# A bf16 copy of the expert weights is written to DRAM during the attention phases and read in the expert phase

## The chip, the cores and the metric

The program runs on all 8 cores of one Trainium2 chip. The batch has 8 sequences and each core computes one of them, with its own copy of all weights; the cores don't exchange anything. The metric is the time in device microseconds of the slowest core, from start to end of the program.

## What is computed

One transformer layer on x of 2048 tokens by 2048 features per core: layer norm, attention with an added memory term, layer norm, and a mixture of eight experts (two per token, but computed for all tokens and weighted by `combine`) plus a shared expert.

```python
x = x + attn(layernorm(x))        # 32 query heads of 64, 8 key/value heads, softmax over 2048 tokens
#   attn: q,k,v = x@Wq.T, x@Wk.T, x@Wv.T ; softmax(q k^T / 8) v * (1-w)
#         + w * (elu(q) @ memory) / (elu(q) @ memory_norm)
# mixture:
for e in range(8):
    out = silu(x @ gate_w[e]) * (x @ up_w[e]) @ down_w[e]     # 2048x1408, 2048x1408, 1408x2048
    acc = acc + combine[:, e] * out
shared = silu(x @ s_gate_w + s_gate_b) * (x @ s_up_w + s_up_b) @ s_down_w + s_down_b   # 2816 wide
x = x + acc + shared
```

All inputs, the weights too, arrive in DRAM as float32. The matmuls run on bf16.

## The kernel before

The kernel is written with explicit semaphores. There is one block, and each engine (TensorE, VectorE, ScalarE, GpSimd, and the sync engine SP, which only issues DMAs) works through its own list of instructions in the order in which the Python code emits them. A wait in such a list holds everything that stands behind it in the same list. `EngProxy` (line 64 on) records every compute operation of VectorE, ScalarE and GpSimd at line 70, so the profile shows these by their tiles.

The work is in four parts. `barrier` (line 227), at which all five engines meet, stands behind the prologue, behind phase A and behind phase B.

**Prologue** (`emit_prologue`). GpSimd makes a bf16 copy of Wq in DRAM: sixteen times, it loads 128 x 2048 elements of float32 into the bf16 tile `stage` (the DMA converts, line 263), waits until they have landed, writes the tile to `wq_scr` (line 267) and waits for that. It never has a load and a store in flight together.

**Phase A** (`emit_phase_a`, four blocks of 512 tokens). SP waits until VectorE and ScalarE have done the block before and loads the block of x into `xblk` with four DMAs (line 431). Layer norm makes `xln1T`; TensorE makes keys and values of the block (lines 482 and 492). GpSimd waits for `xln1T` and writes it to `xln1T_scr` with four DMAs (line 518); after its few loads of Wk and Wv in the first block that is all that GpSimd has to do in this phase.

**Phase B** (`emit_phase_b`, four blocks). SP loads `xblk` and `xln1T` again (lines 544, 549). GpSimd feeds Wq through two tiles `wq_kc0` and `wq_kc1`, 32 loads in turn (line 571), while TensorE computes the queries (line 593, the "Q projection"). Then come elu, the memory term, and 16 pairs of heads in a pipeline (`_emit_slot`): TensorE computes scores (line 797), ScalarE the exponentials (`probs_e`, `probs_o`), TensorE the product with the values (line 748), VectorE normalises. For the odd head of each pair the result `tmp2b` sits in the wrong partitions, so GpSimd adds it into `xblk` by an accumulating DMA (line 852). There is one `tmp2b`: VectorE's copy into `rzB_sb` ahead of the `tmp2b` of one pair waits for the accumulating DMA of the pair before (semaphore `s_acc`, counted as `acc16`). At the block's end GpSimd writes `xblk` to `x2_scr` (line 650).

**Phase C** (`emit_phase_c`, four strips of 512 tokens). SP loads the strip into `acc` (line 877), then come layer norm, the router, and `_emit_expert` ten times (eight experts and two halves of the shared one). Each expert is three runs of 176 matmuls of 512 columns: gate (line 1076), up (line 1124) and down (line 1196). The weights go through two tiles of 2048 x 1408, `slot0` and `slot1`. GpSimd issues their loads, four converting DMAs each: gate (line 1016) when the up run of the expert before has released the slot, up (line 1101) when the gate run begins, down (line 1136) when the gate run has ended. So one load is in flight at a time, next to one run of matmuls. All ten experts are loaded again in each of the four strips.

Of the kernel before, what the change touches and what calls it, by code (L numbers as in the profile page):

```python
# [6 lines left out]
BF16 = mybir.dt.bfloat16  # L7
# [4 lines left out]
P = 128  # L12
D = 2048
S = 2048
NCH = 16
# [6 lines left out]
IFF = 1408  # L22
ICH = 11
NEXP = 10
# [26 lines left out]
def bump(c, nm, k=1):  # L51
    setattr(c, nm + "_n", getattr(c, nm + "_n") + k)
    return getattr(c, nm + "_n")
# [24 lines left out]
def build_program(taps=(), phases=("P", "A", "B", "C")):  # L78
    nc = bass.Bass("TRN2", target_bir_lowering=False)
    c = Ctx()  # L80
# [25 lines left out]
    c.xln1T_scr = nc.dram_tensor("xln1T_scr", [P, NCH, S], BF16, kind="Internal").ap()  # L106
    c.wq_scr = nc.dram_tensor("wq_scr", [P, NCH, D], BF16, kind="Internal").ap()
    c.x2_scr = nc.dram_tensor("x2_scr", [P, NCH, S], F32, kind="Internal").ap()

    c.psA = nc.alloc_psum_tensor("psA", [P, 1536], F32)  # L110
    c.psB = nc.alloc_psum_tensor("psB", [P, 1536], F32)
# [86 lines left out]
    c.stage1 = pr.sb("stage1", [P, D], BF16)  # L198

    for nm in ("s_x", "s_wm", "s_wg", "s_wu", "s_wd", "s_wq0", "s_wq1",  # L200
               "s_sc", "s_acc", "s_o",
               "s_pe", "s_dv", "s_ac", "s_gp", "s_bar"):
        setattr(c, nm, nc.alloc_semaphore(nm))
        setattr(c, nm + "_n", 0)
    c.u_pe_end = 0
    c.tap_list = []

    with nc.Block() as bigblk:
        if "P" in phases:
# [17 lines left out]
def barrier(c, bigblk):  # L227
    tgt = c.s_bar_n + 5
    for name in ("tensor", "vector", "scalar", "gpsimd", "sync"):
        def body(eng, _t=tgt):  # L230
            eng.nop().then_inc(c.s_bar, 1)
            eng.wait_ge(c.s_bar, _t)
        getattr(bigblk, name)(body)
    c.s_bar_n = tgt

# [179 lines left out]
def emit_phase_a(c, bigblk, blki):  # L417
    nc = c.nc
    scol = blki * BLK

    bk = bigblk
    if True:
# [13 lines left out]
        x_ready = c.s_x_n  # L436
# [32 lines left out]
    bk2 = bigblk  # L469
    if True:  # L470
        pe0 = c.s_pe_n

        @bk2.tensor
        def _(t):
            t.wait_ge(c.s_dv, xln_done)
            t.wait_ge(c.s_wm, wv_ready)
            for dkc in range(4):
                ps = (c.psA[:, 0:512], c.psA[:, 512:1024])[dkc % 2]
                if dkc >= 2:
                    t.wait_ge(c.s_dv, xln_done + dkc - 1)  # L480
                for kc in range(NCH):
                    ins = t.matmul(ps, c.wkT_sb[:, 512 * kc + 128 * dkc:512 * kc + 128 * (dkc + 1)],
                                   c.xln1T[:, 512 * kc:512 * (kc + 1)],
                                   start=(kc == 0), stop=(kc == NCH - 1))
                ins.then_inc(c.s_pe, 1)
                bump(c, "s_pe")
            for tc4 in range(4):
                ps = (c.psA[:, 1024:1536], c.psB[:, 0:512])[tc4 % 2]
                if tc4 >= 2:
                    t.wait_ge(c.s_dv, xln_done + 4 + tc4 - 1)  # L490
                for kc in range(NCH):
                    ins = t.matmul(ps, c.xln1T[:, 512 * kc + 128 * tc4:512 * kc + 128 * (tc4 + 1)],
                                   c.wvT_sb[:, 512 * kc:512 * (kc + 1)],
                                   start=(kc == 0), stop=(kc == NCH - 1))
                ins.then_inc(c.s_pe, 1)
                bump(c, "s_pe")

        @bk2.vector
        def _(v):
            vp = EngProxy(c, v, "s_dv")  # L500
            for dkc in range(4):
                ps = (c.psA[:, 0:512], c.psA[:, 512:1024])[dkc % 2]
                v.wait_ge(c.s_pe, pe0 + dkc + 1)
                vp.tensor_copy(c.kT[:, S * dkc + scol:S * dkc + scol + BLK], ps)
            for tc4 in range(4):
                ps = (c.psA[:, 1024:1536], c.psB[:, 0:512])[tc4 % 2]
                tc = 4 * blki + tc4
                v.wait_ge(c.s_pe, pe0 + 4 + tc4 + 1)
                vp.tensor_copy(
                    c.v_aug[:, 520 * tc:520 * (tc + 1)].rearrange("p (h e) -> p h e", h=NH)[:, :, 0:DH],  # L510
                    ps.rearrange("p (h e) -> p h e", e=DH)
                )

        @bk2.gpsimd
        def _(g):
            g.wait_ge(c.s_dv, xln_done)
            for j in range(4):
                g.dma_start(
                    c.xln1T_scr[:, 4 * j:4 * j + 4, scol:scol + BLK],
                    c.xln1T[:, :].rearrange("p (c s) -> p c s", c=NCH)[:, 4 * j:4 * j + 4, :]  # L520
                ).then_inc(c.s_sc, 16)
        bump(c, "s_sc", 64)

def emit_phase_b(c, bigblk, blki):
    nc = c.nc
# [3 lines left out]
    if True:  # L531
# [26 lines left out]
        pe0 = c.s_pe_n  # L558
        dv0 = c.s_dv_n

        @bk.gpsimd
        def _(g):
            g.wait_ge(c.s_sc, sc_prev)
            for half in range(2):
                for kc in range(NCH):
                    idx = half * NCH + kc
                    buf = (c.wq_kc0, c.wq_kc1)[idx % 2]
                    sem = (c.s_wq0, c.s_wq1)[idx % 2]
                    if idx >= 2:
                        g.wait_ge(c.s_pe, pe0 + idx - 1)  # L570
                    g.dma_start(buf[:, :], c.wq_scr[:, kc, :]).then_inc(sem, 16)
# [28 lines left out]
        @bk.vector  # L600
        def _(v):
            vp = EngProxy(c, v, "s_dv")
            slices = [c.psA[:, 0:512], c.psA[:, 512:1024], c.psA[:, 1024:1536],
                      c.psB[:, 0:512], c.psB[:, 512:1024], c.psB[:, 1024:1536],
                      c.psC[:, :], c.psD[:, :]]
            for half in range(2):
                v.wait_ge(c.s_pe, pe0 + NCH * (half + 1))
                for j in range(8):
                    oc = half * 8 + j
                    vp.tensor_copy(c.qT[:, 512 * oc:512 * (oc + 1)], slices[j])  # L610

    bk2 = bigblk
    if True:
# [245 lines left out]
def emit_phase_c(c, bigblk, st):  # L859
# [4 lines left out]
    if True:  # L864
        o_prev = c.s_o_n
        dv_prev = c.s_dv_n
        gp_prev = c.s_gp_n
        sc_prev = c.s_sc_n

        @bk.sync  # L870
        def _(sy):
            sy.wait_ge(c.s_o, o_prev)
            sy.wait_ge(c.s_dv, dv_prev)
            sy.wait_ge(c.s_gp, gp_prev)
            sy.wait_ge(c.s_sc, sc_prev)
            for j in range(4):
                sy.dma_start(
                    c.acc[:, :].rearrange("p (c s) -> p c s", c=NCH)[:, 4 * j:4 * j + 4, :],
                    c.x2_scr[:, 4 * j:4 * j + 4, scol:scol + BLK]
                ).then_inc(c.s_x, 16)  # L880
        bump(c, "s_x", 64)
        x_ready = c.s_x_n

        vb, sb, tb = make_ln_bodies(
            c, c.acc, c.xln2T, (c.ctbf0, c.ctbf1, c.ctsq0, c.ctsq1, c.ctmp),
            pre_wait_v=lambda v: v.wait_ge(c.s_x, x_ready),
            pre_wait_s=lambda s: s.wait_ge(c.s_x, x_ready),
        )
        bk.vector(vb)
        bk.scalar(sb)  # L890
        bk.tensor(tb)
# [98 lines left out]
def _emit_expert(c, bigblk, st, e, comb_dv):  # L990
# [5 lines left out]
    sl_u = (c.slot0, c.slot1)[1 - par]  # L996
    sl_d = sl_g

    if not shared:
        gsrc = c.gate[e].rearrange("(c p) i -> p c i", p=P)  # L1000
        usrc = c.up[e].rearrange("(c p) i -> p c i", p=P)
        dsrc = c.down[e].rearrange("(c p) o -> p c o", p=P)
    else:
        gsrc = c.sgate.rearrange("(c p) i -> p c i", p=P)[:, :, half * IFF:(half + 1) * IFF]
        usrc = c.sup.rearrange("(c p) i -> p c i", p=P)[:, :, half * IFF:(half + 1) * IFF]
        dsrc = c.sdown[half * IFF:(half + 1) * IFF, :].rearrange("(c p) o -> p c o", p=P)

    bk = bigblk
    if True:
        gate_slot_free = c.u_pe_end  # L1010

        @bk.gpsimd
        def _(g):
            g.wait_ge(c.s_pe, gate_slot_free)
            for j in range(4):
                g.dma_start(
                    sl_g[:, :].rearrange("p (ch i) -> p ch i", i=IFF)[:, 4 * j:4 * j + 4, :],
                    gsrc[:, 4 * j:4 * j + 4, :]
                ).then_inc(c.s_wg, 16)
# [40 lines left out]
    if True:  # L1060
# [33 lines left out]
                    sp.activation(c.silu_g[:, 512 * ic:512 * (ic + 1)], pings[ic % 2],  # L1094
                                  AF.Silu)

        @bk2.gpsimd
        def _(g):
            g.wait_ge(c.s_pe, pe0)
            for j in range(4):  # L1100
                g.dma_start(
                    sl_u[:, :].rearrange("p (ch i) -> p ch i", i=IFF)[:, 4 * j:4 * j + 4, :],
                    usrc[:, 4 * j:4 * j + 4, :]
                ).then_inc(c.s_wu, 16)
# [6 lines left out]
    if True:  # L1111
# [17 lines left out]
                bump(c, "s_pe")  # L1129
        c.u_pe_end = c.s_pe_n  # L1130

        @bk3.gpsimd
        def _(g2):
            g2.wait_ge(c.s_pe, g_pe_end)
            for j in range(4):
                g2.dma_start(
                    sl_d[:, :].rearrange("p (ch o) -> p ch o", o=D)[:, 3 * j:min(3 * j + 3, ICH), :],
                    dsrc[:, 3 * j:min(3 * j + 3, ICH), :]
                ).then_inc(c.s_wd, 16)
# [144 lines left out]
```

## Time and profile before

| | us |
|---|---|
| the two timed runs | 9686.46 and 9844.89, median 9765.68 |
| the profiled execution, slowest core | 8820.77 |
| its span, first to last instruction | 8819.2 |
| spans of the eight cores | 8784.5 to 8819.2 |
| phase A, from the first load of x to the barrier | 160 to 593 |
| phase B | 593 to 3404 |
| phase C | 3404 to 8819 |

Times in rows are microseconds from the start of the span, unless they are marked ns. PE is TensorE (PEld its weight loads), DVE VectorE, ACT ScalarE, POOL GpSimd, SP the sync engine. A row of the timeline gives start, duration, engine, line, operation, tiles (written <- read), the count, and in brackets how long the engine sat idle before it and what released it. The engines are idle for different reasons in different phases, so shares over the whole span say little, and the phases have to be read one by one. The profiled execution is 945 us, or 10%, shorter than the median of the timed ones.

### The profile page before, as it was taken

To read this page: it belongs to the slowest core of one execution; us is meant where nothing else is said; L and a number is where in the kernel's file an instruction comes from. 1 tells how busy PE (TensorE), PEld (TensorE's weight loads), DVE (VectorE), ACT (ScalarE), POOL (GpSimd) and SP (SyncE) were. 2 spreads that over 40 slices of the span, in tenths; PEclk is the share of its full clock that TensorE was granted. 3 is DMA by queue.
4 is the path that set the end of the run, shared out by engine and by line. 5 is a ranking of instruction groups with operands and counts; after the bars stand their busy time and mean duration, and the time that the engine had idled before them with its cause. 6 is when DMAs were issued, how large, how long until landed. Compare 5 with 4: busy or idle time off the path is not lost.

```text
span 8819.2 us, 76820 instructions; the slowest of 8 cores (8784.5 to 8819.2 us)
## 1 busy us (share of the span) xinstructions
PE 6696.2 (76%) x28224; PEld 2720.6 (31%) x28224; DVE 2088.8 (24%) x2666; ACT 1794.9 (20%) x2816; POOL 931.3 (11%) x1103
## 2 busy tenths in 40 slices
PE   2444764673674573899997799997799998699998
PEld 1111211121121121344442344443344443244443
DVE  0323332332341433111112211112211112211112
ACT  0101750770571473000000000000000000100000
POOL 1000000000001000111110111110111110111110
PEclk9677767677677675999998899998899999799999
DMA  5121012003003002788886688887588888588886
GB/s 117 57 98 46 5 56 74 4 6 125 3 5 126 2 6 67 126 137 143 146 142 132 111 142 141 141 148 144 99 138 144 144 141 161 85 144 138 142 147 125
DMA packets 312087, 894.74 MB, mean 101 GB/s; under 512 B 15270, under 2 KB 28070, under 8 KB 311719
## 3 DMA queue, kind: packets, MB, share of 16 engines
q0 software_dynamic: 269472, 814.30, 51.7%
q1 hardware_dynamic: 42250, 75.54, 2.5%
q8 instruction: 234, 3.83, 0.2%
q14 instruction: 131, 1.07, 0.0%
HBM read 1536.26 MB, written 50.33 MB: 180 GB/s over the span
## 4 chain that ended last, share of the span: by engine, by line
PE 64%; ACT 14%; DVE 8%; DMA 7%; issue 4%; SPq 1%; POOL 1%; ACTq 0%; DVEq 0%; POOLq 0%
PE psA L1076 18%; PE psB L1196 17%; PE psA L1124 9%; PE psB L1124 8%; ACT probs_e L70 6%; ACT probs_o L70 6%; DMA wq_kc<-wq_scr 3%; PE psC L748 2%; PE psB L806 1%; DVE rows L70 1%; ACT L70 1%; DMA stage<-wqT 1%; PE psA L797 1%; DVE tmpA L70 1%; DMA acc<-x_scr 1%
## 5 line engine op out<-in xcount | busy, mean ns | idle before, releaser
L1076 PE MATMUL psA<-xln2T,slot 128*128 128x512 bf16 x7040 | 1579.8, 388 | 49.4 <-DVE cbB L70 39.5
L1196 PE MATMUL psB<-h_sb,slot 128*128 128x512 bf16 x7040 | 1525.9, 379 | 84.2 <-POOL h_sb L70 75.6
L70 ACT ACT_TABLE_LOAD x134 | 171.9, 1283 | 5450.6 <-PE psA L1076 3181.7
L1076 PEld LDWEIGHTS psA<-xln2T,slot 128*128 128x128 bf16 x7040 | 698.7, 100 | 944.2 <-issue 154.5
L1196 PEld LDWEIGHTS psB<-h_sb,slot 128*128 128x128 bf16 x7040 | 686.0, 98 | 924.1 <-issue 102.8
L1124 PE MATMUL psA<-xln2T,slot 128*128 128x512 bf16 x3840 | 868.0, 379 | 0.0
L797 PE MATMUL psA<-qT,kT 64*128 64x512 bf16 x1536 | 499.9, 483 | 434.6 <-ACT probs_o L70 402.7
L1124 PE MATMUL psB<-xln2T,slot 128*128 128x512 bf16 x3200 | 723.3, 379 | 0.0
L70 DVE TENSOR_TENSOR acc<-psB,acc 128x512 f32<-128x512 f32 x640 | 442.7, 692 | 1167.1 <-PE psB L1196 1167.1
L70 ACT ACTIVATE probs_e<-psA 128x512 bf16<-128x512 f32 x1024 | 611.6, 597 | 93.2 <-PE psA L797 2.7
L70 DVE TENSOR_TENSOR h_sb<-silu_g,psA 128x512 bf16<-128x512 bf16 x192 | 132.0, 688 | 1845.9 <-PE psA L1124 1845.9
L1124 PEld LDWEIGHTS psA<-xln2T,slot 128*128 128x128 bf16 x3840 | 375.7, 98 | 453.1 <-issue 0.3
L70 POOL TENSOR_TENSOR h_sb<-h_sb,cbB 128x512 bf16<-128x512 bf16 x352 | 405.0, 1151 | 766.7 <-DVE h_sb L70 766.7
L1124 PEld LDWEIGHTS psB<-xln2T,slot 128*128 128x128 bf16 x3200 | 313.1, 98 | 377.6
L797 PEld LDWEIGHTS psA<-qT,kT 64*128 64x128 bf16 x1536 | 111.4, 97 | 938.6 <-issue 938.6
L70 ACT ACTIVATE silu_g<-psA 128x512 bf16<-128x512 f32 x352 | 210.2, 597 | 873.4 <-PE psA L1076 873.1
L748 PE MATMUL psC<-probs_e,v_aug 128*65 128x512 bf16 x1024 | 382.7, 515 | 5.8 <-ACT probs_e L70 5.8
L593 PE MATMUL psA<-xln1T,wq_kc 128*128 128x512 bf16 x384 | 119.5, 424 | 342.4 <-DMA xln1T<-xln1T_scr 162.6
L70 DVE RECIPROCAL rows<-psC 1x512 f32<-1x512 f32 x64 | 214.5, 3352 | 457.8 <-PE psC L748 452.2
L70 ACT ACTIVATE probs_o<-psA 128x512 bf16<-128x512 f32 x512 | 305.8, 597 | 48.3 <-ACT probs_e L70 1.5
L70 ACT ACTIVATE probs_o<-psB 128x512 bf16<-128x512 f32 x512 | 305.8, 597 | 48.2 <-ACT probs_e L70 1.5
L852 POOL DMA_DIRECT2D xblk<-tmp2b x64 | 52.1, 815 | 2171.4 <-DVE tmp2b L70 2119.7
(140 smaller groups left out, 4017.2 us busy)
## 6 DMA issues: line engine op xcount, KB each, us to landing
slot<-gate POOLq DMA_DIRECT2D x128, 1408.0 KB, 27.8
slot<-up POOLq DMA_DIRECT2D x128, 1408.0 KB, 25.1
slot<-down POOLq DMA_DIRECT2D x96, 1536.0 KB, 22.3
wq_kc<-wq_scr POOLq DMA_DIRECT2D x128, 512.0 KB, 3.8
slot<-sgate POOLq DMA_DIRECT2D x32, 1408.0 KB, 25.5
slot<-sup POOLq DMA_DIRECT2D x32, 1408.0 KB, 25.2
slot<-sdown POOLq DMA_DIRECT2D x24, 1536.0 KB, 22.6
xblk<-xT SPq DMA_DIRECT2D x32, 1024.0 KB
```

Of the source, the lines that this page charges most:

```text
L70: ins = fn(*a, **k)
L593: ins = t.matmul(slices[j], buf[:, 128 * oc:128 * (oc + 1)], c.xln1T[:, 512 * kc:512 * (kc + 1)], start=(kc == 0), stop=(kc == NCH - 1), s ...
L748: ins = t.matmul(bank[0:65, :], c.v_aug[:, 520 * tc + 65 * h:520 * tc + 65 * (h + 1)], pbuf[:, 512 * tc:512 * (tc + 1)], start=(tc == 0), ...
L797: ins = t.matmul(ps, c.kT[pb:pb + DH, S * kvc + 128 * tc:S * kvc + 128 * (tc + 1)], c.qT[pb:pb + DH, qcol:qcol + 512], start=True, stop=Tr ...
L806: t.matmul(c.psB[0:DH, 1024:1536], c.w1m_col[0:1, :], rz_o, start=True, stop=True).then_inc(c.s_pe, 1)
L852: g.dma_start(c.xblk[DH:P, 512 * oc:512 * (oc + 1)], c.tmp2b[0:DH, :], accum_op=ALU.add).then_inc(c.s_acc, 16)
L1076: ins = t.matmul(pings[ic % 2], sl_g[:, IFF * kc + 128 * ic:IFF * kc + 128 * (ic + 1)], c.xln2T[:, 512 * kc:512 * (kc + 1)], start=(kc == ...
L1124: ins = t.matmul(pings[ic % 2], sl_u[:, IFF * kc + 128 * ic:IFF * kc + 128 * (ic + 1)], c.xln2T[:, 512 * kc:512 * (kc + 1)], start=(kc == ...
L1196: ins = t.matmul(pings[och % 2], sl_d[:, D * ic + 128 * och:D * ic + 128 * (och + 1)], c.h_sb[:, 512 * ic:512 * (ic + 1)], start=(ic == 0) ...
```

## The change

The float32 expert weights are converted to bf16 once. Two new DRAM tensors hold the copy. `_conv_chunks` cuts all weights of phase C into 430 chunks of 128 rows: per expert 32 chunks that are 1408 wide (gate and up) and 11 that are 2048 wide (down). `emit_convert_batch` emits a stretch of them. GpSimd loads a chunk with conversion into `wq_kc0` or `wq_kc1` in turn and SP writes it out; before GpSimd loads a chunk it waits for the write of the chunk two before. Phase A emits 40 chunks at the end of each of its four blocks, phase B 68 chunks behind the Q projection of blocks 0, 1 and 2 and the remaining 66 in block 3. In phase C all weight loads read the bf16 copy, and SP issues them instead of GpSimd; their waits and their tiles are those of before. The first strip waits for all conversions.

```diff
+    c.gu_scr = nc.dram_tensor("gu_scr", [P, 320, IFF], BF16, kind="Internal").ap()
+    c.dn_scr = nc.dram_tensor("dn_scr", [P, 110, D], BF16, kind="Internal").ap()
...
+def emit_convert_batch(c, bigblk, lo, hi, pe_gate=None):
...
+    def gb(g):
+        for i, (srcap, dstap, width) in enumerate(chunks):
+            idx = lo + i
+            par = idx % 2
+            sem_w = (c.s_cv0w, c.s_cv1w)[par]
+            stage = (c.wq_kc0, c.wq_kc1)[par]
+            if pe_gate is not None and i < 2:
+                g.wait_ge(c.s_pe, pe_gate)
+            k = idx // 2
+            if k > 0:
+                g.wait_ge(sem_w, 16 * k)
+            g.dma_start(stage[:, 0:width], srcap).then_inc((c.s_cv0r, c.s_cv1r)[par], 16)
...
+    def sy(s):
+        for i, (srcap, dstap, width) in enumerate(chunks):
...
+            s.wait_ge((c.s_cv0r, c.s_cv1r)[par], 16 * (idx // 2 + 1))
+            s.dma_start(dstap, stage[:, 0:width]).then_inc((c.s_cv0w, c.s_cv1w)[par], 16)
...
@@ emit_phase_a, behind the store of xln1T
+    nconv = 40
+    emit_convert_batch(c, bigblk, c.conv_cursor, c.conv_cursor + nconv)
...
@@ emit_phase_b, GpSimd, ahead of the loads of Wq
             g.wait_ge(c.s_sc, sc_prev)
+            g.wait_ge(c.s_cv0w, cv0w_prev)
+            g.wait_ge(c.s_cv1w, cv1w_prev)
...
@@ emit_phase_b, behind the Q projection
+    q_pe_end = c.s_pe_n
+    nconv = 68 if blki < 3 else (len(c.conv_chunks) - c.conv_cursor - 68 * 0)
...
+    emit_convert_batch(c, bigblk, c.conv_cursor, c.conv_cursor + nconv,
+                       pe_gate=q_pe_end)
...
@@ _emit_expert
+    gsrc = c.gu_scr[:, 32 * e:32 * e + 16, :]
+    usrc = c.gu_scr[:, 32 * e + 16:32 * e + 32, :]
+    dsrc = c.dn_scr[:, 11 * e:11 * e + 11, :]
...
-        @bk.gpsimd
-        def _(g):
-            g.wait_ge(c.s_pe, gate_slot_free)
+        @bk.sync
+        def _(sy):
+            sy.wait_ge(c.s_cv0w, cv_done[0])
+            sy.wait_ge(c.s_cv1w, cv_done[1])
+            sy.wait_ge(c.s_pe, gate_slot_free)
             for j in range(4):
-                g.dma_start(
+                sy.dma_start(
...
```

The loads of up and down move from GpSimd's list to SP's in the same way.

## Rows read from the trace of the kernel before

**Rows 1.** The page: busy time by engine, then DMA by 40 slices.

```profile
PE 6696.2 (76%) x28224; PEld 2720.6 (31%) x28224; DVE 2088.8 (24%) x2666; ACT 1794.9 (20%) x2816; POOL 931.3 (11%) x1103
...
DMA  5121012003003002788886688887588888588886
```

**Rows 2.** Busy time by phase (A, B, C); last columns: granted clock, DMA share, GB/s.

```profile
160.00:593.00 433.00, 200.43 (x656) 66.83 (x656) 150.96 (x244) 50.44 (x76) 18.44 (x25) 0.73 0.24 69
593.00:3404.00 2811.00, 1698.26 (x5728) 511.28 (x5728) 936.40 (x785) 1344.23 (x2148) 131.57 (x207) 0.72 0.14 41
3404.00:8819.00 5415.00, 4769.70 (x21712) 2114.89 (x21712) 993.02 (x1628) 397.26 (x588) 762.26 (x834) 0.94 0.78 135
```

**Rows 3.** Chain that ended last, in order of time, around one expert.

```profile
4005.11 38.16 PE psB L1196 x176
4048.19 39.60 PE psA L1076 x176
...
4171.22 39.53 PE psA L1076 x176
```

**Rows 4.** Busy time in three stretches of one expert; last columns as in rows 2.

```profile
4054.00:4069.00 15.00, 15.00 (x71) 6.82 (x70) 0.00 (x0) 3.66 (x6) 0.00 (x0) 1.00 1.05 163
4075.00:4081.00 6.00, 6.00 (x30) 2.70 (x28) 0.00 (x0) 0.60 (x1) 0.00 (x0) 1.00 1.09 213
4085.00:4090.00 5.00, 5.00 (x24) 2.24 (x23) 0.00 (x0) 0.69 (x2) 1.66 (x3) 1.00 0.01 3
```

**Rows 5.** Timeline of POOL in the prologue: one full cycle of load and store.

```profile
150.37 0.54 POOL L267 DMA_DIRECT2D wq_scr<-stage  x1 [5.32 <-DMA stage<-wqT]
154.13 0.53 POOL L263 DMA_DIRECT2D stage<-wqT  x1 [3.23 <-DMA wq_scr<-stage]
160.00 0.54 POOL L267 DMA_DIRECT2D wq_scr<-stage  x1 [5.35 <-DMA stage<-wqT]
```

**Rows 6.** DMA issues: count, KB on the bf16 side, median us to landing.

```profile
stage<-wqT POOLq DMA_DIRECT2D x16, 512.0 KB, 5.3
wq_scr<-stage POOLq DMA_DIRECT2D x16, 512.0 KB, 3.0
...
xblk<-tmp2b POOLq DMA_DIRECT2D x64, 128.0 KB, 2.7
```

**Rows 7.** Chain that ended last, in order of time: the end of a strip.

```profile
4780.88 11.62 DMA outT<-acc
```

**Rows 8.** Timelines of POOL, SP and DVE in phase A, blocks 0 and 1.

```profile
244.67 3.00 POOL L518 DMA_DIRECT2D xln1T_scr<-xln1T  x4 [72.31 <-DVE xln1T L70]
...
352.44 2.98 POOL L518 DMA_DIRECT2D xln1T_scr<-xln1T  x4 [104.77 <-DVE xln1T L70]
...
275.28 3.26 SPq L431 DMA_DIRECT2D xblk<-xT  x4
...
292.37 0.96 DVE L70 CAST tbf<-xblk 128x512 bf16<-128x512 f32 x2 [17.21 <-DMA xblk<-xT]
```

**Rows 9.** Timelines of PE, POOL and DVE in phase B, block 0.

```profile
729.80 0.48 PE L593 MATMUL psC<-xln1T,wq_kc 128*128 128x512 bf16 x1
...
899.45 0.87 POOL L852 DMA_DIRECT2D xblk<-tmp2b  x1 [173.82 <-DVE tmp2b L70]
925.30 0.83 POOL L852 DMA_DIRECT2D xblk<-tmp2b  x1 [24.98 <-DVE tmp2b L70]
...
923.27 0.68 DVE L70 COPY rzB_sb<-psB 64x512 f32<-64x512 f32 x1 [6.50 <-PE psB L806]
```

**Rows 10.** Chain that ended last, in order of time: the load of `acc`, first two strips.

```profile
3418.66 46.11 DMA acc<-x_scr
...
4794.29 12.42 DMA acc<-x_scr
```

**Rows 11.** Timelines of POOL and DVE at the start of phase C.

```profile
3404.76 3.01 POOL L1016 DMA_DIRECT2D slot<-gate  x4
...
3464.93 0.96 DVE L70 CAST ctbf<-acc 128x512 bf16<-128x512 f32 x2 [67.07 <-DMA acc<-x_scr]
```

## What the change will do to the time: the prediction

> **What bounds the kernel now.** I read the page first. Over the whole span no engine is full and the DMA share changes from slice to slice: near nothing in the attention phases, 8 tenths in the expert phase [rows 1]. So I read the busy time by phase. In phases A and B the DMAs are at 0.24 and 0.14 of their time. In phase C TensorE is busy for 4770 of 5415 us, and the DMAs for 0.78 of it [rows 2]. That invites the thought that phase C waits for weights. The chain of work that ended last says otherwise: around one expert it is made of three runs of 176 matmuls, and the next expert starts 4171.22 - 4048.19 = 123.0 us after this one [rows 3]. Three runs at 38.16 us are 114.5 us of it; the rest is a slow first run and the short chain that spreads `combine` over the partitions. No weight load stands in that chain. The stretches of one expert show why: the DMAs work flat out (163 GB/s into the tiles, at other times 213), and then nothing moves for 5 us, at 3 GB/s, while TensorE goes on [rows 4]. So each load ends some 5 us before the run beside it, and phase C is bound by its matmuls. The margin is thin, but in this execution it isn't used up.
>
> **Phase C after the change.** Half the bytes are read from DRAM and the loads get shorter. Every one of them is hidden already, so its price in the sum is nothing: the cover is the matmul run beside it, 38 us against some 33. On SP the loads stand behind the strip's load of `acc`, where on GpSimd they stood free; the gate weights of a strip's first expert thus start after it. That load takes 12.4 us [rows 10] and layer norm and router come before the first expert, so this is hidden too. One thing is gained. In the first strip the gate load (float32) is issued at 3404.76, ahead of the load of `acc`, which then takes 46.11 us instead of 12.42, and VectorE starts at 3464.93 [rows 10, 11]. With the order turned round I expect 46.1 - 12.4 = 34 us less, once. GpSimd loses the issue of 12 DMAs per expert; it was never the one waited for at length.
>
> **What one converted chunk costs.** GpSimd's load and SP's store use two tiles, and a load waits for the store of the chunk two before. So a tile's cycle is load, then store, and two cycles run side by side: the pace is half the cycle. The prologue does the same with 2048-wide chunks: load 0.53 + 5.35 us, store 0.54 + 3.23 us, 9.6 us per cycle [rows 5], so 4.8 us per chunk with two in flight. The 1408-wide chunk puts 352 KB into the tile. Between the 128 KB and 512 KB rows (2.7 and 5.3 us to landing) I interpolate 2.7 + 2.6 x 224/384 = 4.2 us for its load, plus 0.5 us of issue, and between 2.7 and 3.0 us, with the wait for a semaphore, 3.1 us for its store [rows 6]: 7.8 us per cycle, 3.9 us per chunk. With 320 narrow and 110 wide chunks the mean is (320 x 3.9 + 110 x 4.8)/430 = 4.13 us.
>
> Bounds: no pace can be better than the DMAs' own time. At 163 GB/s for the load [rows 4] and 361 GB/s for the store (4.19 MB in 11.62 us [rows 7]) a narrow chunk takes 2.2 + 1.0 = 3.2 us and a wide one 3.2 + 1.45 = 4.65, mean 3.57. From above: every chunk at the full 4.8 us. The first is the pace of a partner core that streams too; at 213 GB/s it would be 2.7 and 3.9, mean 3.0, which I keep for a rival. I take 4.13: half of a measured cycle is nearest to what the code does.
>
> A rule weighed against this: the Trainium skill, "DMA: Bandwidth & Descriptors", section "Anatomy of one DMA", gives about 2.0 us plus the bytes over 436 GB/s for a DMA from GpSimd. By it, as an estimate, the wide cycle would be 4.4 + 3.2 = 7.6 us and the narrow one 6.5 us, mean pace 3.4 us, and the whole change would cost some 320 us less than by the row. The row has 9.6 us for the wide cycle, so the measurement decides.
>
> **Phase A.** `xln1T` is ready at 244.67, SP issues the next load of x at 275.28 when keys and values are done, and VectorE starts on it at 292.37; the period is 352.44 - 244.67 = 107.8 us [rows 8]. In the changed code 40 stores stand ahead of the next load of x in SP's list, and each waits for its load. So from `xln1T` ready to the next load of x it takes 3 us (four stores of `xln1T`) plus 40 chunks, instead of 30.6 us. Nothing hides the rest: layer norm of the next block needs x, and TensorE and VectorE have only those 31 us of work beside the conversions. Behind the fourth block stands the barrier, in which SP and GpSimd take part, so it costs the same. The 160 chunks are 127 narrow and 33 wide: 127 x 3.9 + 33 x 4.8 = 654 us; less 4 x 27.6 = 110 us that are covered, **+544 us**. Bounds: 561 - 110 = +451, 768 - 110 = +658.
>
> **Phase B.** The 68 chunks start when the Q projection ends, 730.3 [rows 9]. Elu, memory term and the first scores run beside them. But all of them stand ahead of the accumulating DMAs in GpSimd's list. The first of these is issued at 899.45, and VectorE needs it landed for its copy at 923.27, 193 us after the end of the Q projection [rows 9]. The conversions take 68 x 4.13 = 281 us, and issue and landing of that DMA 0.9 + 2.7 us [rows 6, 9]. So VectorE's copy comes at 730.3 + 281 + 3.5 = 1014.8 instead of 923.3, 91.5 us late; scores of the pair after next wait for `tmp2b` and ScalarE, the bound of this pipeline, stops. After that accumulations follow at their pace of 25.9 us and nothing is caught up. Three blocks at 91 and the last (66 chunks) at 83: **+357 us**. Bounds with 3.57 and 4.8 us: +206 and +538. SP's other work in this phase is the next block's loads, a whole block later. The wait that GpSimd has ahead of the Wq loads in block 0 is for the last store of phase A, 3 us beside the load of x.
>
> **Sum.** 544 + 357 - 34 = +867 us. On the profiled execution, 8820.8, that is 9688 us. The median of the timed runs stands 945 us above that execution, so the change is put on it: 9765.7 + 867 = 10633, say 10630. That is only right if what makes the timed runs longer stays as it is. This trace can't show it. The likeliest is a lower granted clock for TensorE in phase C, where it was 0.94 here: all 21120 matmuls of phase C stand on the path, 40 experts x 114.5 us = 4580 us, and a clock lower by 17% makes 945 us of them. The change doesn't touch that. The Trainium skill, "TensorE: Matmul & The Clock Gate", section "What's actually happening" and the notes behind it, describes a peak-current limiter that sets a whole die to 13/16 of the clock; as an estimate that is 4580 x 3/13 = 1057 us, and no row here shows it.
>
> **Rivals.**
> 1. The load and the store overlap better, up to the DMAs' own time at 213 GB/s. Phase A costs 127 x 2.7 + 33 x 3.9 - 110 = 361, phase B 68 x 3.0 - 189.5 = 14.5 in three blocks and 8.5 in the last, 52 in all, phase C gives 34: +380, 10150 us. For it: in phases A and B the DMAs are idle, and so mostly is the partner core. Against it: a small DMA's time is mostly waiting, as 2.7 us for 128 KB shows [rows 6].
> 2. The timed runs are longer because there the weight loads outlast the runs beside them: 945/120 = 7.9 us per run of 176 matmuls, a load of some 46 us instead of 33. Then bf16 sources give it all back: 9766 - 945 + 867 = 9688, within 2% of before; and if the change otherwise costs less than 750 us (my bounds give 623 to 1162) it is faster by over 2%, down to 9766 - 945 + 380 = 9200. This is the way to the other side. For it: the margin of 5 us [rows 4]. Against it: all eight cores stream in the profiled execution too, and the list of waits has no wait of TensorE for a weight load in it.
> 3. Conversions slower than 4.8 us per chunk, because store and load queue behind each other on the same DMA engines or GpSimd writes descriptors more slowly beside VectorE's work in phase B. At 5.5 us: 880 - 110 = 770 in A, 4 x 182 = 728 in B, +1460, 11230 us.
>
> **How the numbers follow.** Conversions exposed at the pace of the prologue's cycle (3.6 to 4.8 us a chunk), timed runs otherwise as before: 0.70, with a range of its own from 9766 + 451 + 206 - 34 = 10389 to 9766 + 658 + 538 - 34 = 10928. Rival 1: 0.10. Rival 2: 0.14, of it 0.08 within 2% and 0.06 faster. Rival 3: 0.06. To hold eight in ten the range takes in the first case and rival 1 with their bounds: 10130 to 10930. 2%, some 195 us, is about what a measurement of this kernel can tell from no change. Slower by more than that: 0.70 + 0.10 + 0.06 = 0.86; the same 0.08; faster 0.06.
>
> **What would show it.** In phase A the period of the stores to `xln1T_scr` grows from 108 to about 245 us, and the long wait is VectorE's for x. In phase B the first accumulating DMA is issued near 1010 - 730 = 280 us after the Q projection, and ScalarE has a hole of some 90 us in the third pair. In phase C the experts keep their 123 us at the same clock, the DMA share falls well below 0.78, and the load of `acc` in the first strip takes 12 us. It is wrong if a chunk's pace lies outside 3.6 to 4.8 us, if the pairs don't wait for the accumulation, or if experts get much shorter than before.

## The result

The kernel became slower. In undisturbed runs it takes 1.1416 times as long as before (95% interval 1.1305 to 1.1527); the profiled executions are 10041.7 us after and 8820.8 us before, +1221 us. The medians of all timed runs are 10175.4 us (11 runs, 10034.9 to 11117.2) and 9754.7 us (10 runs, 8826.6 to 9869.5); they lie only 4.3% apart because in 8 of the 10 runs of before, but in only 5 of the 11 after, some cores had a clearly lower granted TensorE clock, and the others, the undisturbed runs, are the ones compared below. My sum was +867 us. On the footing of the ratio the time would be 1.1416 x 9755 = 11136 us, beyond my range of 10130 to 10930. That the median of after, 10175.4, lies in that range is luck. The direction and the place of the loss were right, the size was 29% too small.

Busy time by phase in the changed kernel: the columns are those of the table of before, and the phases are cut at the same events (first load of x, first load of Wq, last store of `xblk`).

```profile
157.00:1272.00 1115.00, 195.60 (x644) 66.11 (x656) 151.01 (x244) 50.42 (x76) 103.33 (x185) 0.59 0.61 140
1272.00:4644.00 3372.00, 1694.97 (x5700) 510.84 (x5728) 936.14 (x784) 1343.72 (x2148) 274.30 (x475) 0.68 0.41 99
4644.00:10040.00 5396.00, 4740.56 (x21284) 2113.49 (x21712) 992.67 (x1628) 397.18 (x588) 408.26 (x356) 0.94 0.34 136
```

Against [rows 2] phase A grew by 682 us (1115 against 433), phase B by 563 (3372 against 2809, cut at the first of the four stores), and phase C lost 21 (5396 against 5417). TensorE, VectorE and ScalarE are busy about as long as before in each phase. In phase C the DMA share fell from 0.78 to 0.34 and TensorE didn't notice.

These rows compare core 1 of before with core 6 of after, the slowest of each. Cores of one execution differ by up to 27 us in phase C, so here are the means over all eight cores, in us, cut at the same events, for the runs that are compared phase by phase:

| kernel | phase A | phase B | phase C |
|---|---|---|---|
| before | 431 | 2804 | 5415 |
| changed | 1108 | 3373 | 5378 |
| conversions alone | 1112 | 3375 | 5409 |
| before, gate load behind `acc` | 432 | 2816 | 5381 |

By these means phase A grew by 677 us, phase B by 569, and phase C lost 37.

The page's chain, by engine and line, and its row of DMA by slices:

```profile
PE 52%; DMA 26%; ACT 10%; issue 5%; DVE 5%; SPq 1%; POOL 1%; ACTq 0%; DVEq 0%; POOLq 0%
PE psA L1160 16%; PE psB L1280 15%; PE psA L1208 8%; PE psB L1208 7%; ACT probs_e L70 4%; ACT probs_o L70 4%; DMA gu_scr<-wq_kc 4%; DMA wq_kc<-up 4%; DMA wq_kc<-gate 4%; DMA wq_kc<-down 3%; DMA wq_kc<-wq_scr 2%; DMA dn_scr<-wq_kc 2%; PE psC L823 2%; PE psB L881 1%; DMA wq_kc<-sgate 1%
...
DMA  5666567037226505701333332333323333233333
```

The conversions themselves (`wq_kc<-up`, `gu_scr<-wq_kc` and so on) stand in the chain of what ended last: they are not beside the work but on its path. The DMA row shows them as 5 to 7 tenths where [rows 1] has almost nothing.

**Phase A in rows.** Timelines of POOL, SP and DVE in the changed kernel, around the first batch:

```profile
242.01 3.00 POOL L576 DMA_DIRECT2D xln1T_scr<-xln1T  x4 [72.97 <-DVE xln1T L70]
245.00 1.13 POOL L279 DMA_DIRECT2D wq_kc<-gate  x2
256.89 0.53 POOL L279 DMA_DIRECT2D wq_kc<-gate  x1 [10.76 <-DMA gu_scr<-wq_kc]
258.37 0.53 POOL L279 DMA_DIRECT2D wq_kc<-gate  x1 [0.95 <-DMA gu_scr<-wq_kc]
266.40 0.53 POOL L279 DMA_DIRECT2D wq_kc<-gate  x1 [7.50 <-DMA gu_scr<-wq_kc]
267.84 0.53 POOL L279 DMA_DIRECT2D wq_kc<-gate  x1 [0.91 <-DMA gu_scr<-wq_kc]
...
519.49 3.02 POOL L576 DMA_DIRECT2D xln1T_scr<-xln1T  x4 [83.97 <-DVE xln1T L70]
...
443.76 3.56 SPq L489 DMA_DIRECT2D xblk<-xT  x4
...
459.38 0.95 DVE L70 CAST tbf<-xblk 128x512 bf16<-128x512 f32 x2 [187.75 <-DMA xblk<-xT]
```

SP's load of x goes out at 443.76, behind the 40 stores; VectorE has waited 188 us for it; the period is 277.5 us where it was 107.8 [rows 8]. The loads go out in pairs, 1.5 us apart, and then GpSimd waits some 7.5 us for the pair's stores: the two tiles run in lockstep. A tile's cycle is 266.40 - 256.89 = 9.5 us.

**Phase B in rows.** The second pair of block 0; the Q projection ended at 1407.5:

```profile
1732.42 0.88 POOL L927 DMA_DIRECT2D xblk<-tmp2b  x1
1741.74 0.83 POOL L927 DMA_DIRECT2D xblk<-tmp2b  x1 [8.44 <-DVE tmp2b L70]
...
1739.71 0.68 DVE L70 COPY rzB_sb<-psB 64x512 f32<-64x512 f32 x1 [148.27 <-DMA xblk<-tmp2b]
```

The first accumulating DMA is issued 325 us after the Q projection, the 68th chunk just ahead of it, and VectorE waits 148 us for it where it waited 6.5 [rows 9]. Four such holes stand in the list of waits, 580 us.

**What a chunk's DMAs took.** DMA issues of the changed kernel; the last columns are KB on the bf16 side and median us to landing:

```profile
slot<-gu_scr SPq DMA_DIRECT2D x320, 1408.0 KB, 11.5
...
gu_scr<-wq_kc SPq DMA_DIRECT2D x320, 352.0 KB, 2.6
...
dn_scr<-wq_kc SPq DMA_DIRECT2D x110, 512.0 KB, 3.5
wq_kc<-gate POOLq DMA_DIRECT2D x128, 352.0 KB, 5.8
wq_kc<-up POOLq DMA_DIRECT2D x128, 352.0 KB, 5.7
wq_kc<-down POOLq DMA_DIRECT2D x88, 512.0 KB, 7.0
```

A narrow load (1408 wide) takes 5.8 us, not the 4.2 that I interpolated, and a wide one (2048 wide) 7.0 where the prologue's single one takes 5.3 [rows 6].

### The profile page after: what moved, and what is told of

It reads as the page before. It is cut to its first block, busy times and chain, and to the rows that moved or that the text cites. A ratio compares the mean times of both kernels' runs of the same rounds, so it can differ in the third digit from the quotient of the medians.

```text
span 10040.2 us, 78172 instructions; the slowest of 8 cores (9984.4 to 10040.2 us)
## 1 busy us (share of the span) xinstructions
PE 6658.9 (66%) x27756; PEld 2718.0 (27%) x28224; DVE 2088.3 (21%) x2666; ACT 1794.3 (18%) x2816; POOL 805.0 (8%) x1053
## 4 chain that ended last, share of the span: by engine, by line
PE 52%; DMA 26%; ACT 10%; issue 5%; DVE 5%; SPq 1%; POOL 1%; ACTq 0%; DVEq 0%; POOLq 0%
PE psA L1160 16%; PE psB L1280 15%; PE psA L1208 8%; PE psB L1208 7%; ACT probs_e L70 4%; ACT probs_o L70 4%; DMA gu_scr<-wq_kc 4%; DMA wq_kc<-up 4%; DMA wq_kc<-gate 4%; DMA wq_kc<-down 3%; DMA wq_kc<-wq_scr 2%; DMA dn_scr<-wq_kc 2%; PE psC L823 2%; PE psB L881 1%; DMA wq_kc<-sgate 1%
## 5 line engine op out<-in xcount | busy, mean ns | idle before, releaser
L456 PE MATMUL psC<-tbf,ones_col_bf 128*1 128x512 bf16 x64 | 40.1, 627 | 701.2 <-DVE tbf L70 701.2
L70 DVE COPY rzB_sb<-psB 64x512 f32<-64x512 f32 x128 | 87.4, 683 | 1150.4 <-DMA xblk<-tmp2b 579.6
## 6 DMA issues: line engine op xcount, KB each, us to landing
slot<-gu_scr SPq DMA_DIRECT2D x320, 1408.0 KB, 11.5
```

Of the source, the lines that this page charges most:

```text
L70: ins = fn(*a, **k)
L456: t.matmul(c.psC[0:1, :], c.ones_col_bf[:, 0:1], tbf[ch % 2][:, :], start=(ch == 0), stop=(ch == NCH - 1)).then_inc(c.s_pe, 1)
```

## The experiments

Seven kernels were run. Sizes of phases are cut as above. The first four ask where the loss is and what sets the pace of a chunk; the last three what is left when the loss is taken away. The edits are shown shortened, as they would read in the changed kernel. In fact all but the last of these kernels emit the chunks with `emit_conv(c, bigblk, n, tiles)`, which emits the next n chunks, loads on GpSimd and stores on SP, with the waits of `emit_convert_batch` and with numbers and tiles as parameters. The first of them has the numbers of the changed kernel, and its phases A and B are as long (means above).

### Conversions alone, phase C as before

```diff
-    gsrc = c.gu_scr[:, 32 * e:32 * e + 16, :]
+    gsrc = c.gate[e].rearrange("(c p) i -> p c i", p=P)
...
-        @bk.sync
-        def _(sy):
-            sy.wait_ge(c.s_pe, gate_slot_free)
+        @bk.gpsimd
+        def _(g):
+            g.wait_ge(c.s_pe, gate_slot_free)
```

> The conversions as in the changed kernel; phase C reads the float32 weights through GpSimd as before (the bf16 copy is written and not used). Theory: the whole cost is in phases A and B and the bf16 source gives phase C only the shorter load of acc in the first strip. Then phase C is 5417 us long as before, against 5396 in the changed kernel, and the profiled execution is 10040 + 21 = about 10060 us. Rival: the new source and its queue gave back more in phase C than the two traces show (loads that were late in some executions); then phase C is longer than 5450 us and the whole above 10100.

Measured: 10073.2 us, busy time by phase:

```profile
160.00:1282.00 1122.00, 199.08 (x656) 66.74 (x656) 151.02 (x244) 50.45 (x76) 103.70 (x186) 0.59 0.61 139
1282.00:4665.00 3383.00, 1698.97 (x5728) 510.02 (x5728) 936.46 (x784) 1344.22 (x2148) 272.85 (x475) 0.68 0.41 99
4665.00:10071.00 5406.00, 4769.43 (x21712) 2114.43 (x21712) 992.13 (x1628) 397.31 (x588) 764.51 (x836) 0.94 0.76 136
```

The whole loss is there with only the conversions made. In phase C the DMA share is 0.76 again. Over all cores phase C is 31 us longer than in the changed kernel (5409 against 5378). The load of `acc` in the first strip accounts for nearly all of it: it takes 38 to 47 us on the eight cores here and 12 to 17 us there. So taking away half of the bytes gives the forty experts next to nothing, and the rival, a late load that bf16 would cure, isn't seen.

### One tile in phase A

```diff
-            stage = (c.wq_kc0, c.wq_kc1)[par]
+            stage = c.wq_kc0                     # phase A only
```

> As the changed kernel, but phase A converts through one tile, so that a load and a store never overlap with another chunk's. It measures the cycle by itself. Theory 'two loads share': two loads in flight at once slow each other; alone a narrow chunk's cycle is the 7.8 us that I interpolated, and the period of a block in phase A is 3 + 32 x 7.8 + 8 x 9.6 + 77 = about 406 us. Rival 'the cycle is as long alone': my interpolation was wrong about a small converting load; a narrow cycle is 9.4 us alone too, and the period is about 3 + 32 x 9.4 + 8 x 11.5 + 77 = 473 us.

Measured: a period of 635.39 - 248.00 = 387.4 us. Timeline of POOL:

```profile
262.45 0.56 POOL L292 DMA_DIRECT2D wq_kc<-gate  x1 [10.89 <-DMA gu_scr<-wq_kc]
269.91 0.53 POOL L292 DMA_DIRECT2D wq_kc<-gate  x1 [6.90 <-DMA gu_scr<-wq_kc]
277.73 0.53 POOL L292 DMA_DIRECT2D wq_kc<-gate  x1 [7.29 <-DMA gu_scr<-wq_kc]
...
499.84 0.53 POOL L292 DMA_DIRECT2D wq_kc<-down  x1 [8.22 <-DMA dn_scr<-wq_kc]
508.66 0.53 POOL L292 DMA_DIRECT2D wq_kc<-down  x1 [8.30 <-DMA dn_scr<-wq_kc]
```

Alone, a narrow chunk's cycle is 277.73 - 262.45 over two, 7.6 us, and a wide one's 8.8 us; in phase A the median narrow load lands in 4.5 us. The period is 387, where I expected 406. My 7.8 us for the narrow cycle was right to 3%, in part by luck: its load was put at 4.2 us and takes 4.5, and what is left for the store and its wait is 2.6 us and not 3.1. My 9.6 for the wide cycle was a little long. With two tiles the narrow cycle is 9.5 us. So the theory "two loads share" holds, and the rival, that a cycle is as long alone, is out.

### Four tiles in phase A

```diff
-            stage = (c.wq_kc0, c.wq_kc1)[par]
+            stage = c.probs_o0[:, D * (idx % 4):D * (idx % 4 + 1)]   # phase A only, a semaphore pair each
```

> As the changed kernel, but phase A converts through four tiles instead of two. Theory 'latency': each tile's cycle stays 9.4 us, the pace halves to 2.4 us a chunk, and the period of a block in phase A falls from 277 to about 178 us. Rival 'throughput': the pace is already that of the DMAs; the period stays at 277 us. In between lies the bound that I worked out from rows, 3.0 to 3.57 us a chunk: a period of 200 to 223 us. From the two-tile trace I lean to the last, about 215 us.

Measured: a period of 479.96 - 246.98 = 233.0 us. In all these kernels a period is 3 + 40 chunks + 77 us, so the pace is (233.0 - 80.2)/40 = 3.8 us a chunk, against 4.9 with two tiles (277.5 us) and 7.7 with one (387.4 us). I had leaned to a period of 215 us. Busy time within the first batch, one tile, two tiles (the changed kernel) and four:

```profile
260.00:400.00 140.00, 17.40 (x81) 7.71 (x79) 4.16 (x6) 0.00 (x0) 10.08 (x19) 0.58 0.45 98
```

```profile
260.00:400.00 140.00, 10.72 (x49) 4.70 (x48) 2.78 (x4) 0.00 (x0) 15.34 (x29) 0.55 0.71 153
```

```profile
260.00:380.00 120.00, 15.81 (x74) 6.96 (x71) 3.47 (x5) 0.00 (x0) 16.92 (x32) 0.58 0.93 210
```

The DMA share goes 0.45, 0.71, 0.93, the bytes moved 98, 153, 210 GB/s. Doubling what is in flight gave 1.56 times the bytes the first time and 1.37 the second. Two tiles stand between the two regimes that I had treated as alternatives: neither twice the pace of one nor the DMAs' own. With four it is nearly the latter: my bound at 163 GB/s for this batch (32 narrow, 8 wide) is (32 x 3.2 + 8 x 4.65)/40 = 3.5 us. The single DMAs show the sharing. Median us to landing in phase A:

| tiles | narrow load | narrow store | wide load | wide store |
|---|---|---|---|---|
| one | 4.5 | 2.2 | 5.5 | 2.6 |
| two | 5.8 | 2.5 | 7.3 | 3.6 |
| four | 8.0 | 5.6 | 10.7 | 8.4 |

### Fewer conversions in phase B, more in phase A

```diff
-    nconv = 40
+    nconv = 70
...
-    nconv = 68 if blki < 3 else (len(c.conv_chunks) - c.conv_cursor - 68 * 0)
+    nconv = (38, 38, 37, 37)[blki]
```

> As the changed kernel, but only 38 or 37 chunks follow the Q projection in phase B (38 x 4.85 = 184 us, just less than the 193 us until VectorE needs the first accumulating DMA), and 70 stand in each block of phase A. Theory: phase B's cost is only what reaches beyond those 193 us, so phase B is 2809 us long again and the 148 us holes are gone; phase A's cost is linear, 4 x (70 x 4.93 - 27.6) = +1270 us; total about 8820 + 1270 - 21 = 10070 us. Rival: conversions in phase B cost by running beside the pipeline (contention), in proportion to their number; then phase B keeps about 38/68 of its 563 us, 315 us, and the total is near 10380.

Measured, busy time by phase:

```profile
160.00:1858.00 1698.00, 200.84 (x656) 66.92 (x656) 151.04 (x244) 50.54 (x76) 166.79 (x305) 0.56 0.67 149
1858.00:4686.00 2828.00, 1718.50 (x5728) 512.82 (x5728) 936.35 (x784) 1344.37 (x2148) 210.68 (x354) 0.71 0.34 84
4686.00:11116.00 6430.00, 5801.21 (x21712) 2354.38 (x21712) 992.86 (x1628) 397.44 (x588) 407.77 (x356) 0.77 0.28 114
```

Phase B is 2828 us long, 19 more than before, with 150 conversions in it: the holes are gone and the rival's 315 us aren't there. VectorE's copy in the second pair waits 6 us, for TensorE:

```profile
2188.20 0.68 DVE L76 COPY rzB_sb<-psB 64x512 f32<-64x512 f32 x1 [6.09 <-PE psB L884]
```

These rows are of core 3; four other cores have 2878 to 2890 us there, at a granted clock of 0.67 in place of 0.71, and on them, too, VectorE has no wait for the accumulating DMA. Phase A costs 1698 - 433 = 1265 us more than before; 1270 was expected. So both costs are only what reaches beyond the cover, 31 us in phase A and 193 us in phase B.

The total, 11117.7 us where 10070 was expected, says nothing of the placement: in this execution the granted clock in phase C was 0.77 and not 0.94, and phase C took 6430 us. But that shows something that I could only argue. Its chain, in order of time:

```profile
4964.63 48.59 PE psA L1162 x176
...
5028.53 4.20 PE psA L1210 x16
...
5112.01 48.36 PE psA L1162 x176
```

An expert takes 5112.01 - 4964.63 = 147.4 us instead of 123.0 [rows 3], and 16 matmuls mostly take 4.20 us instead of 3.45, at a granted clock of 0.81 (from 5031 to 5057). The weights here are bf16, land in 11.7 us, and no wait of TensorE for them is listed. 40 x 24.4 us = 976 us is just about what the timed runs of before had above its profiled execution, 945 us.

The Trainium skill, "TensorE: Matmul & The Clock Gate", section "Seeing it yourself", gives 13/16 of the clock for a peak-current limiter that holds a die while its cores run dense matmuls. The trace agrees with the ratio: 13/16 is 0.81, and 3.45/4.20 is 0.82. It doesn't agree that the limit is always there under this load: in the profiled execution of before all eight cores ran the experts of the first strip at 0.98 to 0.99.

### All conversions where they should be hidden

```diff
+    # phase A: behind the next load of x in SP's list, ahead of the store of xln1T in GpSimd's
+    emit_conv(c, bigblk, 12, (0, 1))
     xln_done = c.s_dv_n
...
+    # phase B: behind the Q projection
+    emit_conv(c, bigblk, (32, 32, 31, 31)[blki], (0, 1), pe_gate=q_pe_end)
...
         prev["acc16"] = bump(c, "s_acc", 16)
+        emit_conv(c, bigblk, 4, (0, 1))          # behind each accumulating DMA
```

> All 430 conversions, placed where they should be hidden. Phase A: 12 chunks per block that stand in SP's list behind the next load of x and in GpSimd's ahead of the store of xln1T (about 59 us beside a period of 108). Phase B: 32 or 31 chunks behind the Q projection (155 us of 193) and 4 behind each accumulating DMA of the pairs (4 x 4.9 = 20 us of 25.9). Theory: the change costs only what is exposed, so phases A and B return to within 40 us of before, phase C keeps 5396 us, and the time is that of before less 21 us plus that: 8800 to 8850 us undisturbed, ratio 0.997 to 1.003. Rival: the conversions cost by contention wherever they stand (the DMAs move the same bytes); then some hundreds of us remain, 9100 us and up.

Measured: ratio 1.0063 (1.0033 to 1.0092) over the undisturbed runs, 8886.0 and 8888.8 us; the profiled execution by phase:

```profile
160.00:599.00 439.00, 199.92 (x656) 66.67 (x656) 151.01 (x244) 50.42 (x76) 43.78 (x73) 0.73 0.64 156
599.00:3483.00 2884.00, 1696.72 (x5728) 510.64 (x5728) 936.24 (x784) 1344.23 (x2148) 341.42 (x588) 0.71 0.61 146
3483.00:8887.00 5404.00, 4773.41 (x21712) 2115.40 (x21712) 992.37 (x1628) 397.35 (x588) 407.30 (x355) 0.94 0.34 136
```

1221 us have shrunk to 68. All 430 chunks are converted, the DMA share of phases A and B is 0.64 and 0.61, and phase A is 6 us longer than before. The time is 36 us above what I expected: phases A and B were to return to within 40 us of before, and phase B alone is 75 us longer. The place is the end of each block. In POOL's timeline four chunks stand between the last accumulating DMA and the store of `xblk`, which so comes 14.4 us behind that DMA, where in the same block of before it came 3.3 us behind:

```profile
1288.68 0.87 POOL L930 DMA_DIRECT2D xblk<-tmp2b  x1 [6.71 <-DVE tmp2b L76]
1290.42 0.57 POOL L292 DMA_DIRECT2D wq_kc<-gate  x1 [0.87 <-DMA gu_scr<-wq_kc]
1292.55 0.53 POOL L292 DMA_DIRECT2D wq_kc<-gate  x1 [1.56 <-DMA gu_scr<-wq_kc]
1299.64 0.53 POOL L292 DMA_DIRECT2D wq_kc<-gate  x1 [6.56 <-DMA gu_scr<-wq_kc]
1301.13 0.53 POOL L292 DMA_DIRECT2D wq_kc<-gate  x1 [0.95 <-DMA gu_scr<-wq_kc]
1303.08 1.53 POOL L728 DMA_DIRECT2D x_scr<-xblk  x2 [1.43 <-issue]
```

### The same without conversions behind the last pair

```diff
-        emit_conv(c, bigblk, 4, (0, 1))
+        if cur is not None:
+            emit_conv(c, bigblk, 4, (0, 1))
...
-    emit_conv(c, bigblk, (32, 32, 31, 31)[blki], (0, 1), pe_gate=q_pe_end)
+    emit_conv(c, bigblk, (36, 36, 35, 35)[blki], (0, 1), pe_gate=q_pe_end)
```

> As the run with all conversions placed where they should be hidden, but none stands behind the accumulating DMA of the last pair, ahead of the block's store of xblk and of the next block's loads; the four go behind the Q projection instead (36 or 35 chunks, 36 x 4.95 = 178 us of 193). Theory: the 75 us that phase B still had too much there (2884 against 2809) are the four chunks at the end of each block, 4 x 19 us. Then phase B is 2815 us long or less, and the span about 8815 us, that of before less what the order of the loads gives in phase C. Rival: the conversions cost the pairs themselves by contention; then phase B stays near 2880 us.

Measured: 8818.1 us in its one undisturbed run; before took 8820.5 and 8829.3 on the same chip. The rows are of core 5 of the profiled execution, where the clock held; its span is 8810.2 us, and that of core 5 before was 8809.4:

```profile
593.00:3421.00 2828.00, 1688.31 (x5728) 508.19 (x5728) 936.80 (x785) 1344.37 (x2148) 340.41 (x587) 0.72 0.62 149
3421.00:8810.00 5389.00, 4767.65 (x21712) 2114.22 (x21712) 992.66 (x1628) 397.39 (x588) 407.97 (x356) 0.94 0.34 136
```

56 of the 75 us are gone, as the theory says, but 19 remain (I expected 6 or less). Not all of that need be conversions: the last run below converts nothing, its edit touches only phase C, and its phase B is 2816 us long in the mean of its cores, 12 more than before. Here the mean of cores 4 to 7 is 2828, and their phase C is 5378 us, as in the changed kernel. With the conversions as good as free the kernel is level with before. That is the whole worth of the change here: it can be hidden, and then next to nothing is left of it, because phase C never waited for the bytes that it saves.

### The kernel before, with the gate load of the first strip behind the load of `acc`

```diff
             g.wait_ge(c.s_pe, gate_slot_free)
+            if st == 0 and e == 0: g.wait_ge(c.s_x, c.s_x_n)      # acc has landed
```

> The kernel before, with one wait more: in the first strip GpSimd issues the gate load of the first expert only when acc has landed. Theory: the 21 us that the changed kernel gained in phase C come from this order alone and not from the bf16 source. Then phase C is 5396 us long, the load of acc takes 12 to 17 us instead of 46, and the whole is 20 to 34 us shorter than before, ratio 0.996 to 0.998. Rival: the gain needs the smaller source; then the gate load (float32, 35 us, issued 46 us later) is late for the first expert and there is no gain or a loss.

Measured: 8796.1 and 8806.7 us in its undisturbed runs; before, beside it on the same chip, 8826.6, 8826.9, 8827.8 and 8841.4. The two means differ by 8830.7 - 8801.4 = 29 us, 0.3%, from two runs and four, with no interval. Its chain at the start of phase C, and the busy time of phase C:

```profile
3437.43 12.94 DMA acc<-x_scr
```

```profile
3421.00:8805.00 5384.00, 4744.12 (x21284) 2114.62 (x21712) 992.95 (x1628) 397.29 (x588) 765.82 (x836) 0.94 0.79 136
```

The load of `acc` takes 12.94 us instead of 46.11 [rows 10], and phase C is 5384 us long instead of 5417; over all cores it is 34 us shorter, against 37 in the changed kernel. The gate load, float32 and issued 31 us behind the store of `xblk` where it was 3 us behind it before, is still in time. So the one gain of the change in phase C comes, but for some 3 us, from the order of two loads, and one wait brings it without any conversion. This is the fastest kernel of the study.

## Why the prediction was right and where it was wrong

| term | predicted | measured, slowest cores | measured, mean of eight cores |
|---|---|---|---|
| phase A | +544 (451 to 658) | +682 | +677 |
| phase B | +357 (206 to 538) | +563 | +569 |
| phase C | -34 | -21 | -37 |
| sum | +867 | +1221 | +1208 |

The sums are of the whole spans; the prologue is 1 to 3 us shorter after.

**Right: what bounds phase C.** The chain without weight loads and the 5 us in which nothing moves [rows 3, 4] were read rightly. The drop of the DMA share by more than half bought the experts next to nothing: what phase C gained, 37 us over all cores, is the gain in the first strip that I put at 34, and the run that changes only the order of the two loads has 34 of it. The 21 us of the profiled cores come from comparing two different cores.

**Right: where the loss is.** Both mechanisms, the stores ahead of the load of x in SP's list and the chunks ahead of the accumulating DMA in GpSimd's, with their covers of 31 and 193 us, are shown: by the shift (phase B back to within 19 us, phase A +1265 for 1270 expected) and by the placements that hide them (1221 us down to 68, and then to a time level with before).

**Wrong: "two cycles run side by side: the pace is half the cycle".** This is the step that failed. The cycle alone was well estimated, 7.8 us against 7.6. But half of it is the pace only if the second chunk costs the first nothing. Two tiles go in lockstep, so the two loads are in flight together and land in 5.8 us instead of 4.5, and the cycle becomes 9.5 us. The pace was 4.9 us in phase A, where I had 654/160 = 4.09, and 325/68 = 4.8 in phase B, where I had 4.13. In phase A 160 x 0.84 = 135 us of the 138 that were missing come from it. The prediction's own sign of being wrong, a pace outside 3.6 to 4.8 us, was met, though barely.

**In phase B the same error is amplified.** There the cost is the part of 68 chunks that reaches beyond a fixed cover: 0.65 us more a chunk is 44 us per block on top of 91, half again. That makes 4 x 44 = 177 of the 206 us missing. Another 4 x 3.8 = 15 are in the first accumulating DMA, from whose issue to VectorE's copy 7.3 us pass (1732.42 to 1739.71) and not 3.5. The last 14 aren't assigned; two executions differed by as much in phase B. ScalarE stopped as forecast, but for longer: its waits for scores grew from 484 us to 1040, 139 per block and not 90. A difference of two near sizes should have had a wider range than its terms.

**Wrong with it: the upper bound.** "Every chunk at the full 4.8 us" was half of a cycle that I took to be undisturbed, so it was no bound at all: it left out contention, which I had only in rival 3, at 5.5 us a chunk and 0.06. One DMA slowed by another in flight, as in that rival, is what happened, at 4.9, and between two loads more than between load and store. A true upper bound from the same rows would have been the cycle unshared, 7.8 to 9.6 us a chunk (no overlap), with the DMAs' own 3.57 us on the other side; the measured 4.9 lies well inside.

The Trainium skill, "DMA: Bandwidth & Descriptors", section "Issuing engines are not separate DMA queues", says that DMAs from SP and GpSimd run on the same 16 engines and interleave. The trace agrees with it, 4.5 us alone and 5.8 in pairs. It speaks against half a cycle, and I passed over it while I weighed another. The rule of the Trainium skill that I did weigh, in "Anatomy of one DMA" (2.0 us plus the bytes over 436 GB/s), would give, as an estimate with the float32 bytes, 3.7 us for a narrow load. The measured median is 4.5 us with nothing else of the core in flight.

**The other rivals.** Rival 1, near the DMAs' own pace, needs four tiles and not two. Rival 2, that late weight loads make the timed runs longer, has the record against it, though no slower run of before was profiled: with bf16 weights that land in 11.7 us, phase C takes 6430 us at a granted clock of 0.77, and a core whose clock stays up doesn't slow. In one run of before cores 0 to 3 took 8803 to 8824 us at a granted clock of 0.86, and cores 4 to 7 took 9817 to 9859 us at 0.76. Nor does bf16 give anything back: from the shortest to the longest timed run it is 1043 us before (8826.6 to 9869.5) and 1082 us after (10034.9 to 11117.2).

**My base.** Adding the sum to the timed median took the 945 us of the lower clock for a constant part of the time. It isn't: it comes in some runs and not in others, and the median follows how often. The sum should have stood against the profiled execution alone: 9688 us there, 10042 measured.

**Still open.** How much of the sharing is between one core's two loads and how much is the partner core on the same memory wasn't separated; all eight cores convert at once in every kernel run. Nor is it shown how much of the last 19 us in phase B is conversions.

## What to carry to other kernels

A high DMA share next to a matmul-bound stage is not by itself a reason to save bytes: look first for the wait that it causes. If there is none, the best that a conversion ahead of time can do is to cost nothing. When work is added to a queue, list what stands behind it there and how long that can wait; only the part beyond that cover costs, and there every per-item error is amplified. And don't take half of a serial cycle for the pace of two buffers: between the cycle of one and the DMAs' own time the number has to be measured, as one batch in a short kernel. Compare phases over all cores, too: two cores of one execution differed by as much as the gain that was looked for.

## What the runs showed that I had not expected

- Converting loads in flight: 352 KB (bf16 side) with its store takes 7.6 us in one tile; with the batch's mix of sizes the pace is 7.7, 4.9 and 3.8 us a chunk with one, two and four tiles, at DMA shares of 0.45, 0.71 and 0.93.
- A plain bf16 load of 1408 KB, four in flight, lands in a median of 11.5 to 14.6 us from SP, the converting one of the same size on the tile's side in 20 to 28 us from GpSimd, by kernel and core. It reads twice the bytes, so a price of the conversion itself isn't shown.
- A load of 4 MB that every engine waits for took 46 us because a prefetch, which nobody would need for some 150 us, had been issued 12 us ahead of it; with the prefetch behind it, it took 13 us.
- A run that touches only phase C had a phase B 12 us longer than before in the mean of its cores (2816 against 2804). From two executions alone, a difference of that size can't be put down to an edit.
